# Issuing TensorE's attention work by two chunks of keys at a time

**Trace summary.** How to read it: one execution, slowest core, us unless ns; L and a number is a source line. 1 busy time by engine, 2 the same in 40 slices (tenths; PEclk the granted TensorE clock), 3 DMA queues, 4 the chain that set the end, 5 groups by cost and what they waited for, 6 DMA issues and landing times. The chain is left out here.

```text
span 3594.8 us, 48703 instructions
## 1 busy us (share of the span) xinstructions
PE 3103.6 (86%) x12210; PEld 1881.3 (52%) x12210; DVE 3075.5 (86%) x5509; ACT 1830.9 (51%) x3734; POOL 612.3 (17%) x394
## 2 busy tenths in 40 slices
PE   3699989898989898989898989888888998488898
PEld 3455555555555555555555555555555555255554
DVE  4699989898989898989899989898999999267776
ACT  1455555555555555555555555555555555123332
POOL 0111111111111111111111111111111111022332
PEclk7899999999999999999999999999999999699999
DMA  4322222222222222222222222222222210334342
GB/s 144 86 58 55 55 51 57 58 57 51 57 52 57 58 57 58 57 56 57 58 57 58 57 52 49 55 57 58 57 58 57 57 42 7 86 89 99 98 94 61
DMA packets 186708, 223.71 MB, mean 62 GB/s; under 512 B 21241, under 2 KB 122753, under 8 KB 181633
## 3 DMA queue, kind: packets, MB, share of 16 engines
q1 hardware_dynamic: 184960, 217.61, 24.5%
q0 software_dynamic: 1536, 4.20, 0.3%
HBM read 94.33 MB, written 26.74 MB: 34 GB/s over the span
## 5 line engine op out<-in xcount | busy, mean ns | idle before, releaser
L371 PE MATMUL n_pO<-n_pr,n_va 128*65 128x512 f32 x2048 | 1071.3, 605 | 275.6 <-ACT n_pr L445 246.2
L445 ACT ACTIVATE n_pr<-n_pT 128x512 f32<-128x512 f32 x1024 | 608.0, 598 | 489.7 <-PE n_pT L357 398.2
L353 PE MATMUL n_pT<-n_qs,n_ks 128*128 128x512 f32 x1536 | 767.7, 581 | 0.0
L458 POOL TENSOR_TENSOR n_wX<-n_T,n_C 128x768 f32<-128x768 f32 x128 | 216.4, 1690 | 2517.9 <-ACT n_T L401 2517.9
L334 PE MATMUL n_pS<-n_ks,n_qs 128*128 128x512 f32 x2048 | 586.9, 409 | 44.9 <-DMA n_ks<-n_lo 30.9
L371 PEld LDWEIGHTS n_pO<-n_pr,n_va 128*65 128x65 f32 x2048 | 251.5, 136 | 553.8 <-ACT n_pr L445 359.8
L353 PEld LDWEIGHTS n_pT<-n_qs,n_ks 128*128 128x128 f32 x1536 | 287.0, 190 | 374.9 <-issue 353.8
L334 PEld LDWEIGHTS n_pS<-n_ks,n_qs 128*128 128x128 f32 x2048 | 371.0, 193 | 125.1 <-issue 57.6
L504 DVE COPY_PREDICATED n_X<-n_low_bits,n_X 128x752 f32<-128x752 uint8 (+2 forms) x384 | 396.6, 1033 | 37.0
L504 DVE COPY_PREDICATED n_X<-n_high_bits,n_X 128x640 f32<-128x640 uint8 (+2 forms) x384 | 365.9, 953 | 19.6 <-DVE n_X L504 16.7
L395 ACT ACTIVATE n_U<-n_C 128x772 f32<-128x772 f32 x128 | 108.4, 847 | 510.9 <-DVE n_C L467 510.9
(11 more groups left out here) (148 smaller groups left out, 4283.0 us busy)
## 6 DMA issues: line engine op xcount, KB each, us to landing
n_hTb<-hT_scratch SPq DMA_DIRECT2D x32, 1024.0 KB, 4.9
n_ks<-n_hi SPq DMA_DIRECT2D x256, 128.0 KB, 2.4
n_ks<-n_lo SPq DMA_DIRECT2D x256, 128.0 KB, 2.4
n_qs<-n_hi SPq DMA_DIRECT2D x128, 128.0 KB, 2.4
n_qs<-n_lo SPq DMA_DIRECT2D x128, 128.0 KB, 2.4
attnT_scratch<-n_oraw SPq DMA_DIRECT2D x128, 128.0 KB
aT<-attnT_scratch SPq DMA_DIRECT2D x32, 512.0 KB, 4.6
rc<-recip_scratch SPq DMA_DIRECT2D x64, 256.0 KB, 8.5
```

Of the source, the lines that this page charges most:

```text
L353: pe.matmul(bank[:, 0:IW], ks[:, c * 128:(c + 1) * 128], m.qs[pp][h][:, part * IW:(part + 1) * IW], start=(j == 0), stop=False)
L371: pe.matmul(m.pO[0:DH + 1, 0:IW], m.va[pp][:, c, h, :], m.pr[c % RING][:, 0:IW], start=(c == 0), stop=(c == CHUNKS - 1)).then_inc(pv_done, 1)
L445: act.activation(m.pr[c % RING][:, 0:IW], m.pT[c % 2][:, 0:IW], ACT.Exp).then_inc(exp_done, 1)
```

**Timings so far.**

- median of three runs: 3597.68 us
- the profiled execution: 3596.48 us, span 3594.8 us
- PE (matmul): 3103.6 us busy, 86%
- DVE (VectorE): 3075.5 us busy, 86%
- ACT (ScalarE): 1830.9 us busy, 51%
- exponential, L445: 1024 of them, 598 ns each
- L481 DVE, second maximum: 45.9 us idle ahead of it in all, 42.6 us of that waiting for ACT `n_zs` L384
- L395 ACT `n_U`: 510.9 us idle ahead of it, waiting for DVE `n_C` L467

**Task.**

```python
def _cope(q, sim, pos_emb):
    G = jax.nn.sigmoid(sim)
    P = jnp.flip(jnp.cumsum(jnp.flip(G, axis=-1), axis=-1), axis=-1)
    P = jnp.minimum(P, T_MAX - 1)
    ...
    E = jnp.einsum('bnc,ct->bnt', q, pos_emb)
    ...
    w = P - P_floor
    return w * E_ceil + (1.0 - w) * E_floor
...
sim = jnp.einsum('bid,bjd->bij', q, k) * scale
sim = sim + _cope(q, sim, pos_emb)
attn = jax.nn.softmax(sim, axis=-1)
out = jnp.einsum('bij,bjd->bid', attn, v)
```

**Modification.** TensorE's loop over 8 chunks becomes a loop over 4 pairs of chunks. In each, the values of two chunks come first, then the logits of two chunks, then the row (in the third), then the scores (one tile in the first, one in the second, two in the third), then a projection, which now stands behind the scores. ScalarE's order follows: the exponential of chunk 5 ahead of the copy `T`, project(0) after scores(0), the row ahead of scores(2), the output copy ahead of exp(8), and project(2) last. The work itself is the same.

```diff
-    PROJECT_AT = (0, 3, 6)
+    PROJECT_AT = (0, 2, 6)
...
-            for c in range(CHUNKS):
+
+            for c in (0, 2, 4, 6):
                 if back:
                     pe_values(pe, *back, c)
-                    if c + 2 < CHUNKS:
-                        pe_logits(pe, *back, c + 2)
-                if c == 5 and after:
-                    pe_row(pe, *after, uses_before(it, s, c))
+                    pe_values(pe, *back, c + 1)
+                if c < 6 and back:
+                    pe_logits(pe, *back, c + 2)
+                    pe_logits(pe, *back, c + 3)
+                if c == 6 and after:
+                    pe_logits(pe, *after, 0)
+                    pe_logits(pe, *after, 1)
+                if c == 4 and after:
+                    pe_row(pe, *after, uses_before(it, s, c + 1))
+                if front:
+                    for t in {0: (0,), 2: (1,), 4: (2, 3), 6: ()}[c]:
+                        pe_scores(pe, *front, 2 * it + s // UP, t)
                 if c in PROJECT_AT and pj and PROJECT_AT.index(c) < len(pj[2]):
                     rows = g - (1 if c > 5 else 2) if after else 0
                     pe_project(pe, ...)
-                if c in (1, 2, 4, 5) and front:
-                    pe_scores(pe, *front, 2 * it + s // UP, (1, 2, 4, 5).index(c))
-                if c >= 6 and after:
-                    pe_logits(pe, *after, c - 6)
...
             exp(2)
-            project(0)
             exp(3)
             scores(0)
+            project(0)
             if mid:
                 act_round(act, mid[0])
             exp(4)
+            exp(5)
             if mid:
                 act_travel(act, mid[0])
             scores(1)
             if mid:
                 act_bytes(act, mid[0])
                 act_table(act, *mid)
-            exp(5)
             project(1)
             exp(6)
-            scores(2)
             exp(7)
             if after:
                 act_row(act, after[0])
+            scores(2)
             scores(3)
             if front:
                 act_gates(act, *front)
-            exp(8)
-            project(2)
             if back:
                 act_out(act, *back)
+            exp(8)
             exp(9)
+            project(2)
```

**Estimate beforehand.** The prediction took VectorE to set the pace of the near-attention stage. Only slot 4 of each body was to grow, by about 1.2 us, so 16 x 1.2 = 19 us more: 3616 us, range 3596 to 3632 us.

**Effect.** New time over old: 1.0218, so slower.

The changed kernel takes 3674.38 us (median of four runs, 3671.49 to 3681.3) against 3597.18 us before (also of four), a ratio of 1.0218 with a 95% interval of 1.0205 to 1.023. That is 77.2 us more, where 19 us more were forecast. Its profiled execution took 3676.48 us, with a span of 3674.8 us.

A forecast was written before the change was run, and what follows sets the result against it.

The forecast's parts named there:

- 19 us more were forecast: Near-attention stage, slot 4 of each loop body: about 1.2 us longer in each of sixteen bodies, 16 x 1.2 = 19 us.
- the path of the delay: Slot 4: scores, late projection, two values, two logits, exponential 5, then T at about 1676.1 instead of 1674.93; bit masks wait.
- VectorE sets the pace of the stage: Near-attention stage: VectorE is busy 21.72 of 23 us; a new order changes the time only where VectorE waits.
- free in most slots: ScalarE, most slots: T already waits 0.54 us for Tg, about one exponential, so exponential 5 ahead of it costs nothing.
- The projection lost its cover in slot 4: TensorE, slot 4: the 1.95 us projection, before covered by the wait for keys, now follows the scores; about 1.2 us longer.
- The scores end after 0.99 us and the projection after another 1.8 us: TensorE, slot 4: scores start at 1669.48 and end at 1670.47; the projection then takes TensorE to about 1672.3.
- hidden by VectorE's 3 us at the loop's turn: Slot 0: same order as slot 4, but VectorE loses about 3 us at the loop's turn and hides the delay.
- The way to the other side: Pairing gets ScalarE and TensorE ahead; second maximum's zs waits (42.6 us) halve, time about 3595 us; no separate chance given.

**Why the prediction was wrong.**

**What was forecast.** 3616 us with a range of 3596 to 3632 us, and a chance of 0.62 for slower by over 0.2%; measured were 3674.38 us. The direction, the place and the path of the delay were right. The size was off by a factor of four, since TensorE's scores and projection were priced at a clock that the change itself took away.

**The main cause.** Where a new pair of heads begins, in 2 of 8 slots, TensorE must wait for key parts from DMA ahead of the first scores. Before, the first projection ran ahead of that wait and was covered by it. The change puts it behind the scores. TensorE then stands idle for 3.28 us instead of 0.83 us, its granted clock falls from 1.00 to 0.50, and scores and projection, now on VectorE's path, run at half speed. With the projection alone put back ahead of the scores in those two slots, and all else of the change kept, the kernel took 3602.0 us: about 71 of the 77 us were gone.

**How it divides.** With the same matmuls issued once more in the idle time, and the real projection still behind, the clock stayed at 1.00 and the kernel took 3624.29 us. So about 50 us (3674.38 less 3624.29) are due to the long idle time and the clock that fell with it. Another 22 us (3624.29 less 3602.0) are due to the late projection at full clock, close to the 19 us of the forecast. About 6 us (3602.0 less 3596.03) belong to the rest of the change.

**Step by step.**

- VectorE sets the pace of the stage, and only what makes it wait counts: right. Its busy time hardly moved (3075.5 to 3086.4 us), and the time came with its waits for scores (13.3 to 59.8 us) and for U, which ScalarE makes from the scan (0.9 to 33.6 us).
- ScalarE's exponential of chunk 5 ahead of its copy T is free in most slots: right. The six slots of a body in which no pair begins grew by 4.0 us in all, over all bodies. Moving that exponential back made the kernel much slower, 3805.66 us, as TensorE's paired values then wait 2.85 us for it.
- The projection lost its cover in slot 4, the first slot of the second pair of a body, and delays values, logits, exponential 5, T and VectorE's bit masks by 1.2 us: right at full clock, in path and size. With the matmuls issued twice T started 1.14 us later after the scan, the bit masks 1.13 us, and slot 4 grew by 1.1 us.
- The scores end after 0.99 us and the projection after another 1.8 us: this is the step that failed. They took 1.84 and 3.41 us, together 2.5 us more, at a granted clock of 0.50. The forecast took its durations from a row that followed a 0.83 us idle time, and left unasked what the idle time would become without the projection. It is 0.83 us, plus the 1.8 us of the projection, plus about 0.6 us by which TensorE came earlier (with the projection put back it waited 1.45 us, not 0.83). A slot 4 grew by 2.7 to 4.0 us in the loop instead of 1.2.
- What the forecast did not name: ScalarE does the copy of the projection ahead of U, in order. At full clock that was just free (U starts 1.80 us after the scan with or without it). At half clock U started at 4.24 us, and VectorE idled 2.36 us for it. In the changed kernel this wait was not the one that counted, as T, behind the late logits, came later still. In the kernel before with only the first projection moved behind the first scores, it was: VectorE waited 20.6 us in all for U there, and the kernel took 3617.83 us.
- Slot 0, the first slot of the first pair, is hidden by VectorE's 3 us at the loop's turn: right at full clock, where it grew by less than 0.1 us in the loop, and wrong at half clock, where it grew by up to 1.5 us in the loop. Outside the loop, in the first and the last body, there is no such turn, and it grew by 2.5 and 2.3 us. All slots 0 together grew by 17.9 us.
- The way to the other side was that pairing shortens VectorE's waits for ScalarE's `zs` ahead of its second maximum. They fell from 42.6 to 32.5 us, but with the projection put back, and the pairing kept, they were 42.1 us again. So pairing gained nothing there: in the slots where a pair begins, the wait for the scores took the place of a part of them.

**The clock.** The granted clock stayed at 1.00 after every wait for keys of 0.83 to 1.78 us in the stage (28 each in the kernel before, with the projection put back and with the matmuls issued twice, the stage's first wait left out). In the changed kernel it fell after, or late in, each of 28 waits of 3.1 to 3.5 us. With only the late projection added to the kernel before, the waits were of 2.6 to 3.6 us and it fell in 22 of 28: it held in one slot 4 (idle 2.63 us; scores and projection 2.78 us) and fell in another (idle 2.66 us; 4.38 us). With exponential 5 moved back, where TensorE also idles elsewhere in a slot, it fell after all 14 waits of 2.0 to 2.7 us in slots 0. The length of one wait thus does not decide it alone. The page "TensorE: Matmul & The Clock Gate" of the Trainium skill, in its section "HAM oscillation — how this bites in real kernels", describes a kernel whose waits for DMA send TensorE back to half rate, so that the next burst of matmuls starts slowed each time. The trace of the changed kernel agrees, at the two slots of a body in which TensorE waits for keys: in 24 of the 28 the scores already started at 0.50, and in the other four the clock fell within 3 us of their start.

**What to carry to other kernels.**

When an order is changed, look for instructions that ran while their engine would have waited for a transfer: moved behind the wait, they no longer have that cover, and what stands behind them comes later by up to their own duration (here 1.1 us of a slot for 1.8 us of work, at full clock). Then work out how long the bare wait becomes. If it is some microseconds on TensorE, price all that follows it at both levels of the clock before adding it up. And where values of several chunks are taken ahead of the next logits, the last exponential of the group gates them all, so its place in ScalarE's order counts as much as TensorE's.

**What the runs showed of the hardware.**

More TensorE work made the kernel faster: 16 further matmul instructions in each of the two slots, whose result nothing reads, took 50 us off the changed kernel.

After the same idle time the clock did not always fall at the same moment. This makes the slots of one kernel differ, about 25.2 or 26.4 us for slot 4 of the changed kernel with the same instructions. In the shorter kind the clock was still 0.81 over the scores; here are the idle time, the scores and the projection of one (windows; columns: us, busy PE, PEld, DVE, ACT and POOL, then the granted clock, the DMA share, GB/s):

```profile
1517.40:1520.68 3.28, 0.01 (x1) 0.03 (x1) 2.97 (x4) 0.63 (x2) 0.00 (x0) 1.00 0.84 183
1520.68:1521.88 1.20, 1.20 (x4) 0.97 (x5) 1.18 (x8) 0.00 (x0) 0.00 (x0) 0.81 0.13 29
1521.88:1525.08 3.20, 3.20 (x17) 3.19 (x16) 3.03 (x6) 0.60 (x2) 0.00 (x0) 0.54 0.00 0
```

The idle time is the 3.28 us of the other kind, but the fall came later, so the scores took 1.20 instead of 1.84 us.
